# A decoder layer on one core: first and last attention unit reordered in halves, last normalisation moved behind the down projection, final step on three engines

### Which function is being tuned?

```python
def layer(x, ctx, pos, mask, w_mask, w, bias, Wq, Wk, Wv, Wo, A, B, Wr):   # x, ctx: 16 x 64 x 512, f32
    x = x + norm(x) @ block_sparse(w, w_mask).T + bias         # 32 x 32 blocks, w 512 x 512
    h = norm(x)
    q = rope(heads(h @ Wq, 32), pos)                           # 32 heads of 128
    k = rope(heads(ctx @ Wk, 8), pos)                          # 8 key/value heads, 4 query heads on each
    v = heads(ctx @ Wv, 8)
    s = where(mask == 0, -1e9, q @ k.T / sqrt(128))
    x = x + merge(softmax(s) @ v) @ Wo
    f = norm(x)                                                # (f - mean) / sqrt(var + 1e-5), no weights
    gates = softmax(top2(f @ Wr.T))                            # 4 experts
    mid = einsum('tf,erf->ter', f, A)                          # rank 16 for each expert
    return x + sum_e(gates * 4 * einsum('ter,eor->teo', mid, B))
```

### What was edited?

The first unit: the loads of the small weights (A, router, B) move ahead of V's last stores, into rows of another buffer, and VectorE takes each row's mean out of A and the router (the normalisation's subtraction of the mean, done once on the weights). The second unit's queries get banks of their own, the first of them is projected ahead of the first unit's scores, and the turned rows of the last norm go between the query projections. Maxima and sums are joined for each half of the softmax.

The last unit: its output weights are rounded into the place of the query weights, the softmax goes in halves, VectorE normalises it, and four of the additions of the unit before move behind the shift and the sums.

The last normalisation: the raw rows are turned and projected, and the inverse deviation is multiplied into the logits and into the scale of the result. The final step: tiles 0 to 3 are scaled on ScalarE and added on GpSimd, tiles 4 to 7 stay on VectorE.

```diff
-        SMALL_T = [WO[0], QK[1]]
+        SMALL_T = TR
...
+        b_rows = raw[:, CH + 2, 0:CH * ER].rearrange("p (c r) -> p c r", c=CH)
+        ar_rows = raw[0:ER + EXPERTS, CH + 3, :]
...
-        ffn_norm, ffn_xT = ffn[:, 0:UTILES, :], ffn[:, UTILES:2 * UTILES, :]
+        y_scaled, ffn_xT = ffn[:, 0:UTILES, :], ffn[:, UTILES:2 * UTILES, :]
...
+        def q_bank(u, t, h):
+            if isinstance(u, int) and u == 1:
+                return (*QK, *SC)[h]
+            return ring(1 - t, h)
...
+            sp.wait_ge(biased, TILES)
+            sp.dma_start(ar_rows[0:ER, :], lora_a.rearrange("e r k -> (e r) k")).then_inc(d_small, 16)
+            sp.dma_start(ar_rows[ER:ER + EXPERTS, :], w_router).then_inc(d_small, 16)
+            for c in range(CH):
+                sp.dma_start(b_rows[:, c, :].rearrange("p (e r) -> p e r", e=EXPERTS),
+                             lora_b[:, c * P:(c + 1) * P, :].rearrange("e p r -> p e r")).then_inc(d_small, 16)
...
-                sp.wait_ge(f_out, n + 1)
+                sp.wait_ge(f_added if n < UTILES else f_out, n % UTILES + 1)
...
+            def second_q(h):
+                if h < 2:
+                    pe.wait_ge(qk_dve, QK_Q + h + 1)
+                else:
+                    pe.wait_ge(s_turned, h - 1)
+                project_q(1, 1, h)
...
+                w_hi, w_lo = (wq_hi, wq_lo) if isinstance(u, int) and u >= LAST - 1 else (wo_hi, wo_lo)
...
+                if h == 2:
+                    transpose_norm(PAIRS - 1, 1)
+                project_q(0, 0, h, new_wq=0)
             transpose_small()
+            second_q(0)
             scores(0, 0)
-            for h in range(GROUP):
-                next_q(0, 0, h)
+            for h in range(1, GROUP):
+                second_q(h)
             times_v(0, 0, 0)
...
-                    pe.wait_ge(ln_out, 4 * PAIRS + n + 1)
+                    pe.wait_ge(x_added, ADDED_1 + UTILES * (LAST - 1) + n + 1)
                     if n >= 2:
                         pe.wait_ge(tr_act, TR_STAGE1 + n - 1)
-                    transpose_tile(FFN_X[n % 2], ffn_norm[:, n % UTILES, :]).then_inc(tr_filled, 1)
+                    transpose_tile(FFN_X[n % 2], xacc[:, n, :]).then_inc(tr_filled, 1)
...
                 output_tile(KV_HEADS - 1, LAST - 1, 0, i)
+            ffn_transpose(0, 1)
             times_v(KV_HEADS - 1, LAST, 1)
-            ffn_transpose(0, 1)
+            ffn_transpose(2, 3)
             last_out(0)
             last_out(1)
-            ffn_transpose(2, 3)
...
-            unit(0, 0)
+            swap_q(1, 1, 0)
+            move_max(0, 0)
+            move_max(0, 1)
+            exponentials(0)
+            move_sum(0, 0)
+            move_sum(0, 1)
+            swap_q(1, 1, 1)
+            swap_q(1, 1, 2)
+            probs_hi(0, 0)
+            probs_hi(0, 1)
+            swap_q(1, 1, 3)
...
+            act.wait_ge(d_wo, 16 * KV_HEADS)
+            act.wait_ge(qk_filled, QK_Q + GROUP * (LAST + 1))
+            for h in range(GROUP):
+                copy(wq_hi[:, h, :], wo_raw[:, h, :]).then_inc(wo_hi_done, 1)
             output_hi(LAST - 1, 0)
-            round_wo(KV_HEADS - 1)
...
-            move_max(LAST)
+            for j in range(2):
+                move_max(LAST, j)
             exponentials(LAST)
-            move_sum(LAST)
+            for j in range(2):
+                move_sum(LAST, j)
             probs_hi(LAST, 0)
             probs_hi(LAST, 1)
+            ffn_copy_xT(0, 1)
             output_hi(LAST, 1)
             act.wait_ge(b_split, 1)
             copy(b_low_twice[ER:P, :], b_low_twice[0:ER, :].bitcast(F32)).then_inc(b_twinned, 1)
-            ffn_copy_xT(0, 1, 2, 3, 4, 5)
+            ffn_copy_xT(2, 3, 4, 5)
             ffn_exp(0)
             ffn_copy_xT(6, 7)
             ffn_gT_hi(0)
             ffn_exp(1)
             ffn_gT_hi(1)
+            for n in range(UTILES):
+                act.wait_ge(f_y, n + 1)
+                act.wait_ge(f_scale, 1)
+                act.activation(y_scaled[:, n, :], FFN_Y[n][:, :], ACT.Copy, scale=g_scale[:, n:n + 1]).then_inc(f_scaled, 1)
...
+            dve.wait_ge(d_small, 16 * (2 + CH))
+            dve.bn_stats(a_stats[:, :], ar_rows).then_inc(a_step, 1)
+            dve.wait_ge(a_step, 1)
+            dve.bn_aggr(a_mean[:, :], a_stats[:, :]).then_inc(a_step, 1)
+            dve.wait_ge(a_step, 2)
+            dve.tensor_scalar(ar_rows, ar_rows, a_mean[:, 0:1], None, ALU.subtract).then_inc(a_step, 1)
...
+            def last_normalise(j):
+                dve.wait_ge(inverted, 2 * LAST + j + 1)
+                tt(by_block(turned[:, j, :]), by_block(turned[:, j, :]), spread(row_inv[:, j, :]),
+                   ALU.mult).then_inc(probs_ready, 1)
...
+            def first_unit():
+                for j in range(2):
+                    turn_scores(0, j)
+                    cap_scores(0, 0, j)
+                    find_max(0, j)
+                join_max(0, 0)
+                shift(0, 0)
+                q_cos(1, 1, 0)
+                join_max(0, 1)
+                shift(0, 1)
+                find_sum(0, 0)
+                find_sum(0, 1)
+                q_add(1, 0)
+                join_sum(0, 0)
+                join_sum(0, 1)
+                q_cos(1, 1, 1)
+                turn_probs(0, 0)
+                turn_probs(0, 1)
+                q_cos(1, 1, 2)
+                probs_lo(0, 0)
+                probs_lo(0, 1)
+                q_add(1, 1)
+                q_add(1, 2)
+                q_cos(1, 1, 3)
+                q_add(1, 3)
...
+                if h == 2:
+                    second_norm_lo(PAIRS - 1)
                 q_cos(0, 0, h)
                 q_add(0, h)
-            second_norm_lo(PAIRS - 1)
-            unit(0, 0)
+            first_unit()
...
+            def ffn_stats(*tiles):
+                done = 4 * PAIRS + tiles[-1] + 1
+                carry_wait()
+                for j, n in enumerate(tiles):
+                    dve.bn_stats(stats[:, j, :], xacc[:, n, :]).then_inc(ln_stats, 1)
+                dve.wait_ge(ln_stats, done)
+                carry_wait()
+                for j in range(len(tiles)):
+                    dve.bn_aggr(mean_var[:, j, :], stats[:, j, :]).then_inc(ln_aggr, 1)
+                dve.wait_ge(ln_aggr, done)
+                for j, n in enumerate(tiles):
+                    dve.tensor_scalar(f_var[:, n:n + 1], mean_var[:, j, 1:2], EPS, None, ALU.add).then_inc(ln_var, 1)
...
-                dve.tensor_copy(logits, inner[:, :, ER:ER + EXPERTS]).then_inc(f_logit, 1)
+                rstds = f_rstd[:, t * UTILES:(t + 1) * UTILES]
+                dve.wait_ge(ln_rstd, 4 * PAIRS + UTILES * (t + 1))
+                tt(logits, inner[:, :, ER:ER + EXPERTS], rstds.unsqueeze(2).broadcast_to([P, UTILES, EXPERTS]),
+                   ALU.mult).then_inc(f_logit, 1)
...
+                dve.scalar_tensor_tensor(out=g_scale[:, t * UTILES:(t + 1) * UTILES], in0=g_inv[:, :], scalar=LORA_SCALE, in1=rstds,
+                                         op0=ALU.mult, op1=ALU.mult).then_inc(f_scale, 1)
...
             output_lo(LAST - 1, 0)
-            turn_scores(LAST, 0)
-            turn_scores(LAST, 1)
-            cap_scores(LAST, 1, 0)
-            cap_scores(LAST, 1, 1)
-            find_max(LAST, 0)
-            find_max(LAST, 1)
+            for j in range(2):
+                turn_scores(LAST, j)
+                cap_scores(LAST, 1, j)
+                find_max(LAST, j)
+            join_max(LAST, 0)
+            shift(LAST, 0)
+            join_max(LAST, 1)
+            shift(LAST, 1)
             add_output(LAST - 1, 0, 0, ring(1, 0))
-            join_max(LAST)
-            shift(LAST, 0)
-            shift(LAST, 1)
-            add_output(LAST - 1, 0, 1, ring(1, 1))
             find_sum(LAST, 0)
             find_sum(LAST, 1)
-            join_sum(LAST)
-            dve.wait_ge(x_added, ADDED_1 + UTILES * (LAST - 1) + 2)
-            ffn_norm_stats(0, 1)
+            add_output(LAST - 1, 0, 1, ring(1, 1))
+            join_sum(LAST, 0)
+            last_normalise(0)
             turn_probs(LAST, 0)
+            join_sum(LAST, 1)
+            last_normalise(1)
+            probs_lo(LAST, 0)
             turn_probs(LAST, 1)
-            probs_lo(LAST, 0)
             probs_lo(LAST, 1)
-            ffn_norm_apply(0, 1)
             add_output(LAST - 1, 0, 2, ring(1, 2))
             add_output(LAST - 1, 0, 3, ring(1, 3))
             output_lo(LAST, 1)
             dve.wait_ge(x_added, ADDED_1 + UTILES * LAST)
-            ffn_norm_stats(2, 3)
-            ffn_norm_apply(2, 3)
+            ffn_stats(0, 1)
+            ffn_stats(2, 3)
             add_last(0)
             add_last(1)
             dve.wait_ge(x_added, ADDED_1 + UTILES * LAST + 2)
-            ffn_norm_stats(4, 5)
-            ffn_norm_apply(4, 5)
+            ffn_stats(4, 5)
             add_last(2)
             dve.wait_ge(x_added, ADDED_1 + UTILES * LAST + 3)
-            ffn_norm_stats(6)
```

(125 more changed lines are left out.)

2 lines of the change are left out of this document (removed).

### Where does the old version spend its time?

One profiled execution on the slowest core, in us unless ns is written; L12 is line 12 of the kernel. 1 busy time (PEld: TensorE's weight loads), 2 busy tenths in 40 slices (PEclk: granted clock), 3 DMA queues, 4 the chain that ended last, 5 costly groups with the idle time before them and its releaser, 6 DMA issues.

```text
span 607.5 us, 9321 instructions
## 1 busy us (share of the span) xinstructions
PE 569.3 (94%) x2978; PEld 472.2 (78%) x2978; DVE 486.6 (80%) x844; ACT 294.1 (48%) x591; POOL 250.2 (41%) x205
## 2 busy tenths in 40 slices
PE   5989999999749999999999999999999999996795
PEld 4977888887638888888788887888888888885684
DVE  5888777757678879797897978879798797975876
ACT  4453242433466456545636645654664565444411
POOL 0353505016257338516524831761573385133310
PEclk9999999999989999999999999999999999997899
DMA  8961515155902090273228119124620901710003
GB/s 294 333 166 48 157 36 173 35 174 93 202 0 105 4 206 35 69 117 90 104 41 166 52 51 161 49 100 82 126 104 1 206 35 69 119 19 0 2 1 138
DMA packets 65802, 60.16 MB, mean 99 GB/s; under 512 B 6836, under 2 KB 52148, under 8 KB 65784
## 3 DMA queue, kind: packets, MB, share of 16 engines
q1 hardware_dynamic: 65784, 59.93, 38.8%
HBM read 45.76 MB, written 10.49 MB: 93 GB/s over the span
## 4 chain that ended last, share of the span: by engine, by line
PE 79%; DVE 9%; issue 4%; POOL 2%; ACT 2%; SPq 2%; DMA 2%; DVEq 0%; POOLq 0%; ACTq 0%
PE bank L451 23%; PE bank L452 22%; PE bank L453 22%; PE bank L654 5%; PE bank L635 5%; PE bank L716 1%; PE bank L457 1%; DVE late L1008 1%; SPq L408 1%; DVE rope_tmp L1008 1%; DMA turned<-in_L_ffn_B 1%; DVE raw L1043 1%; POOL wide_lo L1472 1%; POOL rstd L1477 1%; DMA raw<-in_ctx 1%
## 5 line engine op out<-in xcount | busy, mean ns | idle before, releaser
L771 ACT ACTIVATE rope_tmp<-bank 64x512 f32<-64x512 f32 x160 | 94.8, 592 | 127.9 <-PE bank L453 98.8
L451 PE MATMUL bank<-wide_hi,mid_hi 128*128 128x512 f32 x320 | 126.1, 394 | 6.9 <-POOL wide_lo L1472 5.0
L1532 POOL TENSOR_TENSOR rope_tmp<-rope_tmp,sinT 128x512 f32<-128x512 f32 x64 | 82.1, 1292 | 119.7 <-ACT rope_tmp L771 119.7
L452 PE MATMUL bank<-wide_lo,mid_hi 128*128 128x512 f32 x320 | 125.3, 391 | 0.0
L453 PE MATMUL bank<-wide_hi,mid_lo 128*128 128x512 f32 x320 | 125.2, 391 | 0.0
L1472 POOL TENSOR_TENSOR wide_lo<-raw,wide_hi 128x512 fp32r<-128x512 f32 x64 | 84.7, 1356 | 42.5 <-ACT wide_hi L771 42.5
L451 PE MATMUL bank<-xnT_hi,wide_hi 128*128 128x512 f32 x256 | 101.8, 398 | 0.3 <-POOL wide_lo L1472 0.3
L452 PE MATMUL bank<-xnT_lo,wide_hi 128*128 128x512 f32 x256 | 100.1, 391 | 0.0
L453 PE MATMUL bank<-xnT_hi,wide_lo 128*128 128x512 f32 x256 | 99.7, 389 | 0.0
L1008 DVE TENSOR_TENSOR rope_tmp<-bank,cosT 128x512 f32<-128x512 f32 x80 | 55.1, 689 | 54.5 <-ACT rope_tmp L771 53.2
L451 PEld LDWEIGHTS bank<-wide_hi,mid_hi 128*128 128x128 f32 x320 | 60.7, 190 | 20.7 <-POOL wide_lo L1472 5.4
(11 more groups left out here) (128 smaller groups left out, 938.6 us busy)
## 6 DMA issues: line engine op xcount, KB each, us to landing
late<-v_scratch SPq DMA_DIRECT2D x64, 256.0 KB, 6.3
raw<-in_L_xattn_Wq SPq DMA_DIRECT2D x8, 1024.0 KB, 9.3
raw<-in_L_xattn_Wo SPq DMA_DIRECT2D x8, 1024.0 KB, 5.1
v_scratch<-turned SPq DMA_DIRECT2D x16, 256.0 KB, 2.5
v_scratch<-pT_second SPq DMA_DIRECT2D x16, 256.0 KB, 3.0
k_rot<-k_rot SPq DMA_DIRECT2D x7, 512.0 KB, 3.0
raw<-in_ctx SPq DMA_DIRECT2D x8, 256.0 KB, 4.6
q_mem<-in_L_xattn_Wv SPq DMA_DIRECT2D x4, 512.0 KB, 6.3
```

The source lines that it names most:

```text
L451: pe.matmul(dst, lhs[0], rhs[0], start=first, stop=False)
L452: pe.matmul(dst, lhs[0], rhs[1], start=False, stop=False)
L771: return act.activation(dst, src, ACT.Copy)
L1532: pool.tensor_tensor(swapped[:, b, :], swapped[:, b, :], sinT[:, t * UTOK:(t + 1) * UTOK], ALU.mult).then_inc(rope_sin, 1)
```

### How long did it take before?

| | |
|---|---|
| time, median of 3 runs | 610.79 us (609.19 to 613.08) |
| profiled execution: its own time | 609.33 us |
| profiled execution: span of the instructions | 607.5 us |
| busy share of the span: PE, DVE, ACT, POOL | 94%, 80%, 48%, 41% |
| granted TensorE clock, mean | 0.984 |
| PE busy by stretch: 170 to 180 us | 3.02 of 10 us |
| PE busy by stretch: 190 to 220 us | 30.0 of 30 us |
| PE busy by stretch: 550 to 560 us, with its granted clock | 6.69 of 10 us, 0.66 |
| GpSimd, 128x512 f32 multiply (normalising), mean | 1,197 ns |

### Did it help?

New time over old: 0.9866, so faster.

| | before | after |
|---|---|---|
| time, median | 611.33 us (609.19 to 613.08, 4 runs) | 603.12 us (601.80 to 604.14, 4 runs) |
| ratio, with its 95% interval | | 0.9866 (0.9828 to 0.9905) |
| span of the profiled execution | 607.5 us | 600.0 us |

The account below looks back on a forecast made before the run. TensorE was taken to bound the loop (94% busy), so only its idle time at both ends and the tail were counted: 4 + 7 - 1.5, some 9 us off 610.8 us, hence 602.0 us, range 598.0 to 607.0.

Parts of the forecast that it names:

- the head: Start of the attention, first two units: TensorE's two waits go or shrink, second unit's projections begin about 4 us earlier.
- the tail: After the last output projection: VectorE's seven last results become four, GpSimd adds four; grows by about 1.5 us.
- The end: Last unit: 5.0 us weights wait goes, last output projection starts 6 us earlier, four transposes leave its middle: about 7 us.
- the wait was worth more than its length: Last unit: turned scores to matmul with V, 20.3 us, counted at 13 to 14 without the late addition and in halves.
- The order of the steps: Head: normalisation starts about 2.5 us earlier, second unit's scores wait about 2.5 us behind probabilities, its projections begin about 4 earlier.
- strongest way to the other side: Clock falls in TensorE's short waits, slowing projections by half; head gains nothing, tail's additions cost 5 against the end's 4: 612 us.
- Sign and mechanism: Tail: GpSimd's additions, about 1.2 us each, end about where VectorE's last result did; four more stores follow: 1.5 us longer.

### Why was the prediction right, and where its terms were off?

The time came out at 603.12 us against 602 forecast; 8.2 us were gained of the 9 forecast. The main cause is the end of the attention stage, and in it the wait for the last output weights. Between the last unit's scores and the first down projection 7.67 us fell away (39.58 to 31.91), about the whole net gain; with the early weights alone 6.01 us did. The loop ahead of it took 337.57 us in both kernels. The forecast terms add up to 9.5 us, and the two profiles differ by 7.5: against them the head was counted too high and the tail too low, and both made the forecast too good. That the median still came within 1.1 us of the forecast is in part luck: the medians lie 0.7 us further apart than the two profiled executions.

**The end (forecast 7 us, measured 7.67).** The kernel before rounded and split the last output weights only after the unit before had its outputs, and TensorE waited 5.0 us for the low part. That the wait was worth more than its length was read rightly: VectorE's in-order stream held an addition of an output tile ahead of the softmax's shift, and stood still there for 5.8 us, so the late weights delayed the softmax too. With the early weights alone, put on the kernel before, this stretch fell by 6.01 us to 33.57, and the kernel's ratio was 0.9897. With the weights late again in the changed kernel it rose by 3.96 us to 35.87 (607.57 us). Both ways the early weights carry most of it. The two numbers differ, probably, because the additions moved behind the shift and the sums shield the softmax from the same wait: with late weights VectorE stood still at its two additions for 6.4 us in the old order and for 3.5 us in the new one. That was not tried by itself. Part of the wait's price is probably the clock behind it: from 550 to 560 us it was 0.66 in the kernel before and 1.00 with the early weights alone. The remaining 1.66 us are not shown as a gain of anything: the same instructions took 31.91 us here in one profile and 33.76 in another. How the halves, VectorE's normalising, and the folded norm share in it wasn't tried.

**The folded norm.** From the first down projection to the last it is 7.96 us with and without it, so behind the output projection it saves nothing: there TensorE has one wait, 0.25 us for ScalarE's copy of the turned rows, before and after. It takes the transposes of two tiles out from between the output projections (eight matmuls, 1.03 us in the kernel with the early weights alone) and the statistics out of the last softmax; what that gave can't be told from the 1.66 us.

**The head (forecast 4 us, measured 1.9 between the two profiles): a term that was mis-sized.** The order of the steps was right: counted from the first query projection the first unit's matmul with V came 6.3 us earlier (29.2 against 35.5 us), and the second unit's scores, behind the late rotations, 3.5 us earlier (35.7 against 39.2). What the sum left out is the clock. TensorE now waits twice, 5.3 and 2.8 us, with 3.7 us of matmuls between; the granted clock was 0.52 over those, the lower of its two levels, and 0.55 over the second unit's scores, which took 3.30 us. In the kernel before, behind one wait of 8.3 us, they took 2.00. With matmuls of no use filled into both waits the scores took 1.95 us and the head gained 3.5 us in all (59.46 against 62.97), close to the forecast. The prediction had the clock only as its strongest way to the other side; a part of that came true.

The clock also sets what the head is compared with. The kernel with the early weights alone has the old head unchanged, and its profile took 66.62 us for it, since the clock fell behind the 3.2 us wait for the small weights; four profiles of the new head without the filling took 61.01 to 61.07. So the head gained 1.9 us against the one execution of the old head and 5.6 against the other, and the forecast of 4 lies between them.

The Trainium skill, "TensorE: Matmul & The Clock Gate", section "HAM oscillation — how this bites in real kernels", describes this pattern for waits on transfers: such a wait between bursts of matmuls puts the engine back to its slow clock, and the next burst starts slow. The traces agree, here with waits for VectorE: 1.85 us for eight matmuls of 128x256 behind the wait and 1.23 with the wait filled.

**The tail (forecast 1.5 us longer, measured 2.67).** Sign and mechanism were right, the size too small. ScalarE and GpSimd relieve VectorE of half its results, so VectorE is done early, but GpSimd's four additions take 4.97 us in a row, against 4.70 us for seven results on VectorE. With the final step back on VectorE alone the tail was 13.61 us, where the kernel before has 13.59, instead of 16.26, and the kernel took 600.91 us. With only the stores of VectorE's tiles issued first the tail was 14.78 us: 1.48 us are the order of the stores, since four finished tiles waited for GpSimd's fourth. The other 1.19 us were not forecast. They lie nearly all behind the last addition: from its end to the end of the span it is 3.7 us with the stores reordered (598.9 - 595.18), and 2.6 us where VectorE made the results one by one (607.5 - 604.86). The last store was issued 0.35 us behind that addition in the one and 0.03 us in the other, and the span ended 3.4 and 2.6 us behind this issue.

The Trainium skill, "Trainium Architecture — The Big Picture", section "The five engines, in one table", names streaming elementwise work as what GpSimd is not for, at half of VectorE's speed. The trace agrees: 1.27 us an addition there, 0.67 us a result on VectorE.

**Not forecast:** 0.6 us of the profile's difference lie ahead of the first query projection. That stretch was 145.2 to 147.8 us long in the profiles of kernels that differ only behind it, so the 0.6 us tell nothing of the change.

### What carries over to other kernels?

A wait of the bounding engine can be worth more than its length where another engine's in-order stream holds, ahead of its own chain, a step that depends on the late work; look for that step's idle time before pricing the wait. Work moved to an idle engine shortens a tail only if that engine's whole share, and the transfers that queue behind it in issue order, end earlier than the busy engine would have; add both up first. And where one long wait of TensorE is cut into two shorter ones, price the matmuls that follow at the lower clock. Before a difference of a few microseconds is read from two profiles, look whether the same instructions took the same time in a third: here the clock alone moved an unchanged head by 3.65 us.

### What did the runs show of the hardware?

The clock can fall behind quite short waits, and not each time. In the last unit TensorE waits 1.6 us, works 1.2 us, and waits 1.5 us, the same in the changed kernel and in the one with the final step on VectorE. In the first profile the second half of the matmul with V took 1.22 us, in the second 2.08 (timeline):

```profile
562.17 1.22 PE L666 MATMUL bank<-pT_second,late 128*128 128x256 f32 x8 [1.54 <-DVE pT_second L1047]
```

```profile
564.48 2.08 PE L666 MATMUL bank<-pT_second,late 128*128 128x256 f32 x8 [1.55 <-DVE pT_second L1043]
566.36 1.91 PE L468 MATMUL bank<-con,xacc 128*128 128x128 f32 x8
```

The granted clock of 560 to 570 us was 1.00 in the first and 0.66 in the second, and the stretch from the last scores to the first down projection 31.91 and 33.76 us. Of the two other profiles with these waits, the one with the stores reordered had 1.22 and 31.92 us, the one with the head's waits filled 2.08 and 32.55. So this end of the kernel has a cost of up to 1.85 us that one execution pays and another doesn't, though the instructions are the same; a single profile doesn't tell which. The same holds for a longer wait: behind the 3.2 to 3.3 us wait for the small weights the old head's first scores took 1.95 us in one execution and 3.68 in another.

Stores that queue up also cost more each: in the kernel before, issued as VectorE's results came, they took 332 to 370 ns on the queue and landed after 2.0 to 2.2 us; in the changed kernel, bunched behind GpSimd, up to 555 ns and 2.9 us.
